# Rotary attention, first pass: tiles of two heads over two PSUM banks, rings of two and three

## The chip, the cores and the metric

One core of a Trainium2 chip runs the whole kernel. The metric is the time of one execution on the device in microseconds, as a median of several runs. The page of the profile and its trace come from one further execution.

## The reference

A block of a transformer is computed on four sequences of 1024 tokens with 128 features: a layer norm and rotary attention, a feed-forward block, a second attention with a relative bias, and the feed-forward block again, each added to the stream. The change touches the first of the four alone. Cut to what matters here:

```python
q, k, v = (qkv[0], qkv[1], qkv[2])           # 4 sequences x 16 heads x 1024 tokens x 8
q = _apply_rope(q, cos, sin)
k = _apply_rope(k, cos, sin)
att = jnp.einsum('bhqd,bhkd->bhqk', q, k) * scale
att = jnp.where(causal[None, None], att, -jnp.inf)
att = jax.nn.softmax(att, axis=-1)
out = jnp.einsum('bhqk,bhkd->bhqd', att, v)
```

## The kernel before

Rotary attention runs over 16 units (`UNITS`); a unit is four heads of one sequence. Queries and keys of a unit lie in `stack[i]` as bfloat16 parts, two heads side by side in the free direction and two in the partitions: even heads in rows 0 to 63, odd heads in rows 64 to 127 (`q_side`, `k_side`, lines 554 to 558).

**First pass** (`scores1`, line 775): it finds the maximum of each row of scores. TensorE writes scores with queries in the partitions, and VectorE takes maxima along the keys straight from PSUM (`banks`, line 717). The work of one head is cut into 9 tiles of one PSUM bank, 512 columns each (`FIRST_PASS`): two for the blocks on the diagonal, which begin with a matmul that adds the causal mask (line 782) and then have four products of 128 columns; one of four products of 128 columns, two of two products of 256, four of one product of 512. Four heads make 36 tiles (`TILES`), in an order that spreads the eight masked ones (`first_pass_order`). They go round a ring of three banks: tile n may be written when the maximum of tile n - 3 has been taken (`p1_max`, line 780).

**Second pass** (`scores2`, line 802): scores with keys in the partitions, minus the row maximum, which is already in the stack. ScalarE takes the exponential of each score block into SBUF (line 686), GpSimd zeroes the part above the diagonal where there is one (line 608), and TensorE multiplies with the values (`weighted`, line 809). A unit has twelve steps (`SECOND_PASS`, `STEPS`), pairs of a block of 512 queries and 128 keys. Steps 0, 4, 5, 6, 7 and 8 have 512 columns, steps 1 and 9 have 384, 2 and 10 have 256, 3 and 11 have 128. Each step has four score matmuls, one per head, that go round a ring of four banks (`psS`, `RING_2`). In the same ring stand the transposed output of a half of the queries (after steps 1 and 5) and the transposed maxima of the next unit (after step 8). `ring_free` (line 789) waits for whoever used the bank four places before.

**The order on TensorE** is written out by hand (`IN_A_STEP`): score of head 0, a place, score 1, a place, score 2, a place, score 3, a place, then the weighted values of the step before. `interleave` spreads the first-pass tiles of the coming units over the 48 places of a unit, in proportion to the columns of the steps: the tiles of unit u + 1 up to step 6 (`LATER` is 7), of unit u + 2 from step 7. `join_max` (line 726) joins the maxima at step 7; GpSimd splits them into three bfloat16 parts, TensorE transposes them after step 8 (line 836) and ScalarE scales them (line 700). At the start all tiles of unit 0 and the first of unit 1 (`EARLY`) run alone. ScalarE also copies the finished output from PSUM after steps 0 and 4 (line 669) and its transposed form before steps 2 and 6 (line 663).

The eight banks: 0, 1, 2 and 7 for the second pass, 3, 4, 5 for the first pass, 6 for the output.

Of the kernel before, what the change touches and what calls it, by code (L numbers as in the profile page):

```python
# [20 lines left out]
P = 128  # L21
B, T, D = 4, 1024, 128
NT = B * T // P
CH = 512
# [17 lines left out]
G4 = 4  # L42
UNITS = B * HEADS // G4
# [403 lines left out]
DIAGONALS = [([(qt, qt, 1, qt % TPC) for qt in range(lo, lo + TPC)], (TPC, 1, 0, lo, 1)) for lo in (0, TPC)]  # L447
# [3 lines left out]
FIRST_PASS = DIAGONALS + ONES + TWOS + FOURS  # L451
# [3 lines left out]
SECOND_PASS = [(qc, kt, max(0, kt * P - qc * CH)) for qc in range(T // CH) for kt in range((qc + 1) * TPC)]  # L455
STEPS = len(SECOND_PASS)
DIAG_STEPS = [s for s, (qc, kt, _) in enumerate(SECOND_PASS) if kt >= qc * TPC]
TILES = G4 * len(FIRST_PASS)


def first_pass_order():

    masked = [(f, h) for f in range(len(DIAGONALS)) for h in range(G4)]
    plain = [(f, h) for f in range(len(DIAGONALS), len(FIRST_PASS)) for h in range(G4)]
    order = []
    for n, tile in enumerate(masked):
        order += [tile] + plain[n * len(plain) // len(masked):(n + 1) * len(plain) // len(masked)]
    return order


ORDER_1 = first_pass_order()
RING = 3
RING_2 = 4
assert TILES % RING == 0


IN_A_STEP = (0, "place", 1, "place", 2, "place", 3, "place", "product")
SLOTS_1 = IN_A_STEP.count("place")
# [6 lines left out]
def interleave():  # L485

    weight = [CH - off + P for _, _, off in SECOND_PASS for _ in range(SLOTS_1)]
    order = list(range(LATER * SLOTS_1, STEPS * SLOTS_1)) + list(range(LATER * SLOTS_1))  # L490
    out, at, seen = [None] * len(weight), 0, 0
    for place in order:
        seen += weight[place]
        upto = -(-TILES * seen // sum(weight))
        out[place] = (at, upto)
        at = upto
    return out


PLACES = interleave()  # L500
# [23 lines left out]
def rope_attention(nc, g, block, f):  # L524
# [4 lines left out]
    with ExitStack() as c:  # L529
        sb = lambda name, shape, dt=F32: c.enter_context(nc.sbuf_tensor(name, shape, dt))  # L530
        sem = lambda name: g.ctx.enter_context(nc.semaphore(name))
        stack, vu, mx, m_all, mmax, mrest, mrow, oT, o_raw, rden = (
            g.stack, g.vu, g.mx, g.m_all, g.mmax, g.mrest, g.mrow, g.oT, g.o_raw, g.rden)
# [10 lines left out]

        g.o_norm = o_norm
        bank = lambda n, k=1: g.ps[:, n * CH:(n + k) * CH]
        psS = [bank(7), bank(0), bank(1), bank(2)]
        ps1 = [bank(RING + n) for n in range(RING)]
        psO = bank(6)

        def ring(kind, n):
# [2 lines left out]
        def q_side(i, h):  # L554
            return stack[i][(h % 2) * HALF:(h % 2 + 1) * HALF, 0, h // 2, :]

        def k_side(i, h):
            return stack[i][(h % 2) * HALF:(h % 2 + 1) * HALF, 1, h // 2, :]
# [156 lines left out]
        @block.vector  # L715
        def _(dve):
            def banks(u, lo, hi):
                for n in range(lo, hi):
                    f, h = ORDER_1[n]
                    tiles, w, kind, qt, step = FIRST_PASS[f][1]  # L720
                    dve.wait_ge(p1_done, u * TILES + (n + 1))
                    src = ps1[n % RING][:, 0:tiles * w * P].rearrange("p (t k) -> p t k", t=tiles)
                    dst = mx[:, kind, (h % 2) * 2 + h // 2, qt:qt + (tiles - 1) * step + 1:step]
                    dve.reduce_max(dst, src, AX.X).then_inc(p1_max, 1)  # L724

            def join_max(u):
                dve.wait_ge(p1_max, TILES * (u + 1))
                if u > 0:
                    dve.wait_ge(mmax3, u)
                dve.reduce_max(m_all[:, :], mx[:, :, :, :].rearrange("p k h q -> p (h q) k"), AX.X).then_inc(joined, 1)  # L730
                dve.wait_ge(joined, u + 1)

            def reciprocal(n):
                dve.wait_ge(o_in, n + 1)
                dve.reciprocal(rden[:, :, :], o_raw[:, :, :, HD_A]).then_inc(o_rden, 1)

            def half(u, first, ahead=True, after=True):
                for s in range(STEPS):
                    if ahead and s == LATER:
                        join_max(u + 1)  # L740
                    for slot in range(SLOTS_1):
                        if ahead if s < LATER else after:
                            banks(u + 1 if s < LATER else u + 2, *PLACES[s * SLOTS_1 + slot])
                        if slot == 0:
                            if s == 3 and not first:
                                reciprocal(u * 2 - 1)
                            if s == TPC + 3:
                                reciprocal(u * 2)
                    if not ahead and s == 5:
                        front_vector_stream(dve, g, f, False)  # L750
                    if not ahead and s == 8:
                        front_vector_normal(dve, f)

            dve.memset(mx[:, :, :, :], LOW).then_inc(mx_set, 1)
            dve.wait_ge(mx_set, 1)
            dve.wait_ge(g.ffn_in_place, 3)
            dve.memset(psO, 0.0).then_inc(o_cleared, 1)
            banks(0, 0, TILES)
            join_max(0)
            banks(1, 0, EARLY)  # L760
            half(0, True)
            for u in range(1, UNITS - 3):
                half(u, False)
            half(UNITS - 3, False)
            half(UNITS - 2, False, True, False)
            half(UNITS - 1, False, False, False)
            reciprocal(2 * UNITS - 1)

        @block.tensor
        def _(pe):  # L770
# [1 line left out]

                pe.wait_ge(st_loaded[i], n * (LOADS * 16))

            def scores1(u, i, lo, hi):
                for n in range(lo, hi):
                    f, h = ORDER_1[n]
                    products, diagonal = FIRST_PASS[f][0], f < len(DIAGONALS)
                    if not (isinstance(u, int) and u == 0 and n < RING):
                        pe.wait_ge(p1_max, u * TILES + (n + 1 - RING))  # L780
                    if diagonal:
                        pe.matmul(ps1[n % RING], g.identb[:, :], g.maskq[:, :], start=True, stop=False)
                    for qt, k0, w, col in products:
                        ins = pe.matmul(ps1[n % RING][:, col * P:(col + w) * P], q_side(i, h)[:, qt * P:(qt + 1) * P],  # L784
                                        k_side(i, h)[:, k0 * P:(k0 + w) * P], start=not diagonal,
                                        stop=not diagonal or qt == products[-1][0])
                    ins.then_inc(p1_done, 1)

            def ring_free(kind, n):
# [48 lines left out]
            def half(u, i, first, ahead=True, after=True, filled=0):  # L838
                pe.wait_ge(m_loaded, 32 * (u + 1))
                for s in range(STEPS):  # L840
                    place = 0
                    for what in IN_A_STEP:
                        if isinstance(what, int):
                            scores2(u, i, s, what)
                        elif what == "product" and s > 0:
                            weighted(u, i, s - 1, first)
                        elif what == "product" and not first:
                            weighted(u - 1, (i + 2) % 3, STEPS - 1, False)
                        elif what == "place":
                            if ahead and s < LATER:  # L850
                                scores1(u + 1, (i + 1) % 3, *PLACES[s * SLOTS_1 + place])
                            elif after and s >= LATER:
                                if s == LATER and place == 0:
                                    loaded((i + 2) % 3, filled)
                                scores1(u + 2, (i + 2) % 3, *PLACES[s * SLOTS_1 + place])
                            place += 1
                    if s == 1 and not first:
                        ring_free("out", u * 2 - 1)
                        o_transposed(u * 2 - 1, ring("out", u * 2 - 1))
                    if s == TPC + 1:  # L860
                        ring_free("out", u * 2)
                        o_transposed(u * 2, ring("out", u * 2))
                    if ahead and s == MAX_T:
                        max_transposed(u + 1)
                    if not ahead and s == 2:
                        pe.wait_ge(p1_max, UNITS * TILES)
                        front_tensor_att(pe, g, f)
                    if not ahead and s == 5:
                        front_tensor_projected(pe, g, f)
                    if not ahead and s == 9:  # L870
                        front_tensor_normal(pe, g, f)
# [6 lines left out]
            pe.wait_ge(g.consts, 3)  # L878
            loaded(0, 1)
            pe.wait_ge(g.ones_in[0], 32)  # L880
            scores1(0, 0, 0, TILES)
            pe.wait_ge(g.xnT_taken, NC)
            pe.wait_ge(g.v_in_place, NC)
            max_transposed(0)
# [1015 lines left out]
```

## Time and profile before

| what | value |
|---|---|
| median of 3 runs | 1844.21 us (1843.62 to 1846.1) |
| profiled execution | 1842.8 us |
| its span, first to last instruction | 1841.0 us |
| mean granted TensorE clock | 0.983 |
| busy in the span: TensorE, VectorE, ScalarE, GpSimd | 95%, 67%, 61%, 33% |

The units of rotary attention fill the stretch from about 112 to 540 us. The times of instructions are counted from the start of the span. A busy share of TensorE is no measure of its speed: matmuls are pipelined and each is shown with its latency, so the starts are read rather than the lengths. A line of the order of time stands for a run of like instructions, with their count behind it; the bracket names what ended the idle time before it.

### The profile page before, as it was taken

The page shows a single profiled execution, that of the slowest core. Times are in us where ns is not written, and L with a number is a line of the kernel's source. Part 1 is how long each engine was busy: PE and PEld are TensorE (multiplying, and loading weights), DVE is VectorE, ACT ScalarE, POOL GpSimd, SP SyncE. Part 2 cuts the span into 40 slices and gives each one's busy share as a digit, 9 for nine tenths or more (in the row PEclk, how much of TensorE's full clock was granted, in tenths as well). Part 3 has the DMA queues.
Part 4 walks back from the last instruction along what each step waited for, and adds up shares of the span by engine and source line. Part 5 has one row for each costly group of instructions (what it writes and reads, how often), then busy time and mean ns, then how long its engine had stood idle before and what let it go on. Part 6 is the DMA issues. An engine that isn't in the chain of part 4 may idle for free. (4 is left out here: it accounts for less than half of the span.)

```text
span 1841.0 us, 35195 instructions
## 1 busy us (share of the span) xinstructions
PE 1747.0 (95%) x11897; PEld 939.3 (51%) x11897; DVE 1239.4 (67%) x3009; ACT 1115.0 (61%) x2607; POOL 613.9 (33%) x955
## 2 busy tenths in 40 slices
PE   6789999999988889999999999999999999999888
PEld 3323333333334456666666666666666666666543
DVE  6888888888827756666666666666566666666564
ACT  5448788887873365566566566566566566566422
POOL 6613322332332233333333333333333333333311
PEclk9779999999999999999999999999999999999999
DMA  4501111111101100000000000000000000000011
GB/s 125 158 2 46 39 32 46 46 32 39 29 27 46 41 21 12 13 24 12 13 24 13 14 23 12 18 19 13 22 15 12 24 13 12 24 13 13 19 40 41
DMA packets 57152, 54.62 MB, mean 30 GB/s; under 512 B 7570, under 2 KB 50354, under 8 KB 56982
## 3 DMA queue, kind: packets, MB, share of 16 engines
q1 hardware_dynamic: 56566, 51.18, 9.6%
q8 instruction: 97, 1.59, 0.4%
q10 hardware_dynamic: 416, 1.25, 0.2%
q14 instruction: 73, 0.60, 0.1%
HBM read 36.84 MB, written 11.56 MB: 26 GB/s over the span
## 5 line engine op out<-in xcount | busy, mean ns | idle before, releaser
L1532 POOL TENSOR_SCALAR room<-room,b_rden 128x256 f32<-128x256 f32 (+7 forms) x512 | 376.5, 749 | 720.0 <-DVE b_rden L1620 720.0
L1566 ACT ACTIVATE room<-room,b_neg_max 128x256 f32<-128x256 f32 (+7 forms) x512 | 394.0, 772 | 246.9 <-DVE b_neg_max L1613 246.9
L1613 DVE CUSTOM_DVE_ANT_0 room<-ps,band 128x256 f32<-128x256 f32 (+7 forms) x512 | 359.9, 754 | 151.5 <-PE ps L1721 106.2
L724 DVE TENSOR_REDUCE row_max<-ps 128x1 f32<-128x512 f32 (+2 forms) x576 | 361.2, 682 | 58.8 <-PE ps L784 55.7
L686 ACT ACTIVATE probs<-ps 128x512 f32<-128x512 f32 (+3 forms) x768 | 320.9, 506 | 66.3 <-PE ps L806 63.3
L1730 PE MATMUL ps<-identf,room 128*128 128x128 f32 x2304 | 316.1, 280 | 11.6 <-ACT pair_qk L1556 2.0
L1730 PEld LDWEIGHTS ps<-identf,room 128*128 128x128 f32 x2304 | 252.9, 141 | 108.8 <-issue 56.6
L1721 PE MATMUL ps<-pair_qk 64*128 64x512 f32 (+3 forms) x1536 | 292.8, 507 | 2.8 <-DVE b_neg_max L1613 2.8
L1630 DVE COPY probsT<-ps 128x256 f32<-128x256 f32 (+2 forms) x256 | 137.0, 540 | 106.1 <-PE ps L1730 106.1
L784 PE MATMUL ps<-stack 64*128 64x128 bf16 (+2 forms) x1280 | 182.6, 274 | 8.4 <-DVE row_max L724 5.6
L806 PE MATMUL ps<-stack 64*128 64x512 bf16 (+3 forms) x768 | 180.6, 330 | 1.5 <-ACT probs L686 0.6
L1721 PEld LDWEIGHTS ps<-pair_qk 64*128 64x128 f32 x1536 | 130.2, 187 | 101.1 <-issue 87.8
L608 POOL TENSOR_SCALAR_AFFINE_SELECT probs<-probs 128x256 f32<-128x256 f32 x256 | 103.0, 408 | 186.7 <-ACT probs L686 184.0
L822 PE MATMUL ps<-probs,v_unit 128*9 128x512 f32 (+3 forms) x1536 | 159.9, 488 | 2.9 <-POOL probs L608 2.5
L1699 PE MATMUL ps<-x_normT,w_pair 128*128 128x512 f32 x256 | 140.1, 631 | 0.0
L1630 DVE COPY room<-ps 128x384 f32<-128x384 f32 (+1 forms) x128 | 79.8, 624 | 69.1 <-PE ps L1730 69.1
L1577 ACT COPY probsT<-ps 128x384 f32<-128x384 f32 x192 | 95.3, 496 | 50.9 <-PE ps L1730 47.0
L784 PEld LDWEIGHTS ps<-stack 64*128 64x128 bf16 x1280 | 75.8, 97 | 73.1 <-DVE row_max L724 38.7
L806 PEld LDWEIGHTS ps<-stack 64*128 64x128 bf16 x768 | 56.5, 94 | 100.6 <-ACT probs L686 80.0
L1566 ACT ACTIVATION_READ_ACCUMULATOR room<-room,b_neg_max 128x1 f32 x512 | 97.4, 190 | 0.0
L1556 ACT ACTIVATE pair_qk<-ps 128x512 f32<-128x512 f32 x64 | 37.6, 587 | 94.3 <-PE ps L1699 94.3
L1758 PE MATMUL ps<-probsT,room 128*64 128x256 f32 (+1 forms) x768 | 84.8, 364 | 0.6 <-DVE room L1636 0.6
(181 smaller groups left out, 1933.6 us busy)
## 6 DMA issues: line engine op xcount, KB each, us to landing
band<-bias_rows_dram SPq DMA_DIRECT2D x64, 128.0 KB, 2.1
stack<-qk_parts_dram SPq DMA_DIRECT2D x64, 96.0 KB
qk_parts_dram<-room SPq DMA_DIRECT2D x6, 768.0 KB, 4.8
stack<-qk_parts_dram SPq DMA_DIRECT2D x64, 64.0 KB
bias_rows_dram<-bias_rows_once_dram SPq DMA_DIRECT2D x16, 192.0 KB, 3.8
w_pair<-L_attn_b_Wq SPq DMA_DIRECT2D x33, 64.0 KB, 1.9
w_pair<-L_attn_b_Wk SPq DMA_DIRECT2D x33, 64.0 KB, 2.0
w_pair<-L_attn_b_Wv SPq DMA_DIRECT2D x33, 64.0 KB, 2.0
```

What stands on the lines that cost most here:

```text
L686: act.activation(pt[s % 3][:, h, off:CH], ring("scores", u * (G4 * STEPS) + G4 * s + h)[:, off:CH], ACT.Exp, scale=float(HD_A) ** -0.5).th ...
L724: dve.reduce_max(dst, src, AX.X).then_inc(p1_max, 1)
L784: ins = pe.matmul(ps1[n % RING][:, col * P:(col + w) * P], q_side(i, h)[:, qt * P:(qt + 1) * P], k_side(i, h)[:, k0 * P:(k0 + w) * P], sta ...
L806: pe.matmul(ring("scores", n)[:, off:CH], k_side(i, h)[:, kt * P:(kt + 1) * P], q_side(i, h)[:, qc * CH + off:(qc + 1) * CH], start=True, ...
L822: ins = pe.matmul(psO[32 * h:32 * h + VW, off:CH], vu[i][:, kt, h, :], pt[s % 3][:, h, off:CH], start=kt == 0, stop=kt == last)
L1532: pool.tensor_scalar(p, p, rden[:, slot, k, h:h + 1], 1.0, ALU.mult, ALU.mult).then_inc(norm_done, 1)
L1566: act.activation(p, p, ACT.Exp, bias=mneg[:, slot, k, h:h + 1], scale=-1.0, accum_out=den[:, slot, k, h:h + 1]).then_inc(exp_done, 1)
L1613: dve.tensor_tensor_reduce(out=sc[slot][:, h, lo:lo + w], in0=psS[h][:, lo:lo + w], in1=band[par][:, h, T - w:T], scale=1.0, scalar=-LOW, ...
L1630: dve.tensor_copy(dst, src[:, 0:len(blocks) * P].rearrange("p (h n q) -> p h n q", h=h1 - h0 + 1, q=P)).then_inc(dve_out, 1)
L1699: ins = pe.matmul(dst, w3[:, k // 2, :], x, start=True, stop=True)
L1721: ins = pe.matmul(psS[h][:, at + lo:at + hi], qk[par][rows, 0, qt * P:(qt + 1) * P], qk[par][rows, 1, lo:hi], start=True, stop=True)
L1730: ins = pe.transpose(dst[:, n * P:(n + 1) * P], sc[slot][:, h, lo + b * P:lo + (b + 1) * P], g.identf[:, :])
```

## The change

A first-pass tile now covers two heads, an even and an odd one, in two neighbouring banks. TensorE fills both banks, first both masks where the tile lies on the diagonal, then the products of one head, then those of the other; which head goes first follows the place in the step (`start_half`). VectorE takes the maxima of both heads with one instruction over 1024 columns. There are 18 tiles a unit instead of 36. They go round a ring of two (four banks), and the ring of the second pass has three banks instead of four: 7, 0 and 1.

```diff
-TILES = G4 * len(FIRST_PASS)
+TWOS_1 = 2 * len(FIRST_PASS)
...
-RING = 3
-RING_2 = 4
-assert TILES % RING == 0
+RING = 2
+RING_2 = 3
+assert TWOS_1 % RING == 0
...
-        psS = [bank(7), bank(0), bank(1), bank(2)]
-        ps1 = [bank(RING + n) for n in range(RING)]
+        psS = [bank(7), bank(0), bank(1)]
+        ps1 = [bank(2 + 2 * n, 2) for n in range(RING)]
...
-                    f, h = ORDER_1[n]
+                    f, x = ORDER_1[n]
                     tiles, w, kind, qt, step = FIRST_PASS[f][1]
-                    dve.wait_ge(p1_done, u * TILES + (n + 1))
-                    src = ps1[n % RING][:, 0:tiles * w * P].rearrange("p (t k) -> p t k", t=tiles)
-                    dst = mx[:, kind, (h % 2) * 2 + h // 2, qt:qt + (tiles - 1) * step + 1:step]
+                    dve.wait_ge(p1_done, u * TWOS_1 + (n + 1))
+                    src = ps1[n % RING].rearrange("p (h t k) -> p h t k", h=2, t=tiles)
+                    dst = mx[:, kind, x:G4:2, qt:qt + (tiles - 1) * step + 1:step]
                     dve.reduce_max(dst, src, AX.X).then_inc(p1_max, 1)
...
-            def scores1(u, i, lo, hi):
+            def scores1(u, i, lo, hi, start_half=0):
                 for n in range(lo, hi):
-                    f, h = ORDER_1[n]
+                    f, x = ORDER_1[n]
                     products, diagonal = FIRST_PASS[f][0], f < len(DIAGONALS)
-                    if not (isinstance(u, int) and u == 0 and n < RING):
-                        pe.wait_ge(p1_max, u * TILES + (n + 1 - RING))
+                    if not (u == 0 and n < RING):
+                        pe.wait_ge(p1_max, u * TWOS_1 + (n + 1 - RING))
+                    halves = [ps1[n % RING][:, k * CH:(k + 1) * CH] for k in range(2)]
                     if diagonal:
-                        pe.matmul(ps1[n % RING], g.identb[:, :], g.maskq[:, :], start=True, stop=False)
-                    for qt, k0, w, col in products:
-                        ins = pe.matmul(ps1[n % RING][:, col * P:(col + w) * P], q_side(i, h)[:, qt * P:(qt + 1) * P],
-                                        k_side(i, h)[:, k0 * P:(k0 + w) * P], start=not diagonal,
-                                        stop=not diagonal or qt == products[-1][0])
+                        for k in range(2):
+                            pe.matmul(halves[k], g.identb[:, :], g.maskq[:, :], start=True, stop=False)
+                    for k in (start_half, 1 - start_half):
+                        h = 2 * x + k
+                        for qt, k0, w, col in products:
+                            ins = pe.matmul(halves[k][:, col * P:(col + w) * P], q_side(i, h)[:, qt * P:(qt + 1) * P],
+                                            k_side(i, h)[:, k0 * P:(k0 + w) * P], start=not diagonal,
+                                            stop=not diagonal or qt == products[-1][0])
                     ins.then_inc(p1_done, 1)
...
-                                scores1(u + 1, (i + 1) % 3, *PLACES[s * SLOTS_1 + place])
+                                scores1(u + 1, (i + 1) % 3, *PLACES[s * SLOTS_1 + place], 1 - place % 2)
...
-                                scores1(u + 2, (i + 2) % 3, *PLACES[s * SLOTS_1 + place])
+                                scores1(u + 2, (i + 2) % 3, *PLACES[s * SLOTS_1 + place], 1 - place % 2)
```

`first_pass_order`, `interleave` and the waits on `p1_max` count in tiles of two heads in the same way.

## Rows read from the trace of the kernel before

**Rows 1.** Windows: one unit; busy us (instructions) per engine, then clock, DMA share, GB/s.

```profile
323.49:350.47 26.98, 26.31 (x245) 9.12 (x241) 23.23 (x40) 21.82 (x54) 8.09 (x23) 1.00 0.14 40
```

**Rows 2.** TensorE in order of time, one unit: start, us, line, what, count [idle <-releaser].

```profile
328.92 0.39 PE L806 MATMUL ps<-stack 64*128 64x512 bf16 x1
...
332.03 1.05 PE L822 MATMUL ps<-probs,v_unit 128*9 128x512 f32 x8
...
333.60 0.28 PE L806 MATMUL ps<-stack 64*128 64x256 bf16 x2
...
335.76 0.28 PE L806 MATMUL ps<-stack 64*128 64x128 bf16 x4
...
336.19 0.62 PE L822 MATMUL ps<-probs,v_unit 128*9 128x256 f32 x8
...
336.74 0.39 PE L806 MATMUL ps<-stack 64*128 64x512 bf16 x1
...
338.70 0.39 PE L806 MATMUL ps<-stack 64*128 64x512 bf16 x2
...
340.65 1.04 PE L822 MATMUL ps<-probs,v_unit 128*9 128x512 f32 x8
...
342.22 0.39 PE L806 MATMUL ps<-stack 64*128 64x512 bf16 x1
...
343.19 1.05 PE L822 MATMUL ps<-probs,v_unit 128*9 128x512 f32 x8
...
344.17 0.39 PE L806 MATMUL ps<-stack 64*128 64x512 bf16 x1
...
344.49 0.39 PE L782 MATMUL ps<-mask_query_key,identb 128*128 128x512 bf16 x1
...
344.81 0.23 PE L784 MATMUL ps<-stack 64*128 64x128 bf16 x1
...
346.06 0.39 PE L784 MATMUL ps<-stack 64*128 64x128 bf16 x4 [0.34 <-DVE row_max L724]
...
347.36 0.39 PE L806 MATMUL ps<-stack 64*128 64x512 bf16 x1
...
350.47 0.26 PE L836 MATMUL ps<-identb,max_parts 128*96 128x128 bf16 x1
...
350.66 0.34 PE L806 MATMUL ps<-stack 64*128 64x384 bf16 x2
...
350.83 0.38 PE L784 MATMUL ps<-stack 64*128 64x256 bf16 x2
...
353.10 0.29 PE L806 MATMUL ps<-stack 64*128 64x256 bf16 x2
```

**Rows 3.** Groups by line and shape over 11 units: exponentials; busy, mean ns | idle before.

```profile
L686 ACT ACTIVATE probs<-ps 128x512 f32<-128x512 f32 x264 | 138.1, 611 | 18.6 <-PE ps L806 17.3
...
L686 ACT ACTIVATE probs<-ps 128x256 f32<-128x256 f32 x87 | 27.5, 385 | 10.1 <-PE ps L806 10.1
...
L686 ACT ACTIVATE probs<-ps 128x128 f32<-128x128 f32 x88 | 18.5, 280 | 11.3 <-PE ps L806 10.8
```

**Rows 4.** ScalarE in order of time, the same unit.

```profile
331.73 1.70 ACT L686 ACTIVATE probs<-ps 128x384 f32<-128x384 f32 x4
...
339.56 2.12 ACT L686 ACTIVATE probs<-ps 128x512 f32<-128x512 f32 x4
...
342.64 4.20 ACT L686 ACTIVATE probs<-ps 128x512 f32<-128x512 f32 x8
```

**Rows 5.** VectorE in order of time, the same unit.

```profile
337.20 4.87 DVE L724 TENSOR_REDUCE row_max<-ps 128x1 f32<-128x512 f32 x8 [0.21 <-PE ps L784]
...
344.60 0.38 DVE L730 TENSOR_REDUCE row_max_joined<-row_max 128x32 f32<-128x128 f32 x1
...
345.31 0.69 DVE L724 TENSOR_REDUCE row_max<-ps 128x4 f32<-128x512 f32 x1 [0.33 <-PE ps L784]
```

**Rows 6.** ScalarE in order of time, the last unit.

```profile
528.43 7.52 ACT L686 ACTIVATE probs<-ps 128x512 f32<-128x512 f32 x16 [0.39 <-PE ps L806]
```

More of the change, by code:

```diff
@@ L457 @@
 DIAG_STEPS = [s for s, (qc, kt, _) in enumerate(SECOND_PASS) if kt >= qc * TPC]
-TILES = G4 * len(FIRST_PASS)
+TWOS_1 = 2 * len(FIRST_PASS)
 def first_pass_order():
-    masked = [(f, h) for f in range(len(DIAGONALS)) for h in range(G4)]
-    plain = [(f, h) for f in range(len(DIAGONALS), len(FIRST_PASS)) for h in range(G4)]
+    masked = [(f, x) for f in range(len(DIAGONALS)) for x in range(2)]
+    plain = [(f, x) for f in range(len(DIAGONALS), len(FIRST_PASS)) for x in range(2)]
     order = []
@@ L493, in interleave @@
         seen += weight[place]
-        upto = -(-TILES * seen // sum(weight))
+        upto = -(-TWOS_1 * seen // sum(weight))
         out[place] = (at, upto)
@@ L718, in banks @@
                 for n in range(lo, hi):
-                    f, h = ORDER_1[n]
+                    f, x = ORDER_1[n]
                     tiles, w, kind, qt, step = FIRST_PASS[f][1]
-                    dve.wait_ge(p1_done, u * TILES + (n + 1))
-                    src = ps1[n % RING][:, 0:tiles * w * P].rearrange("p (t k) -> p t k", t=tiles)
-                    dst = mx[:, kind, (h % 2) * 2 + h // 2, qt:qt + (tiles - 1) * step + 1:step]
+                    dve.wait_ge(p1_done, u * TWOS_1 + (n + 1))
+                    src = ps1[n % RING].rearrange("p (h t k) -> p h t k", h=2, t=tiles)
+                    dst = mx[:, kind, x:G4:2, qt:qt + (tiles - 1) * step + 1:step]
                     dve.reduce_max(dst, src, AX.X).then_inc(p1_max, 1)
             def join_max(u):
-                dve.wait_ge(p1_max, TILES * (u + 1))
+                dve.wait_ge(p1_max, TWOS_1 * (u + 1))
                 if u > 0:
@@ L757, in _ @@
             dve.memset(psO, 0.0).then_inc(o_cleared, 1)
-            banks(0, 0, TILES)
+            banks(0, 0, TWOS_1)
             join_max(0)
@@ L865, in half @@
                     if not ahead and s == 2:
-                        pe.wait_ge(p1_max, UNITS * TILES)
+                        pe.wait_ge(p1_max, UNITS * TWOS_1)
                         front_tensor_att(pe, g, f)
@@ L880, in _ @@
             pe.wait_ge(g.ones_in[0], 32)
-            scores1(0, 0, 0, TILES)
+            scores1(0, 0, 0, TWOS_1)
             pe.wait_ge(g.xnT_taken, NC)
```

## The prediction

> **What bounds the kernel now.** The change touches the rotary attention alone, so the first view is the table by windows over one unit (four heads of one batch) in steady running. A unit takes 26.98 us; TensorE shows 26.31 us busy at a granted clock of 1.00 (the 2.4 GHz level), VectorE 23.23, ScalarE 21.82 [rows 1]. No engine is far below the others, so shares can't decide; order must.
>
> The second view is TensorE's order of time in one unit. A unit has twelve steps, s0 to s11, each begun by its first second-pass score; ten of them start at: s0 328.92, s2 333.60, s3 335.76, s4 336.74, s5 338.70, s6 342.22, s7 344.17, s8 347.36, s9 350.66, s10 353.10 us [rows 2]. A step is four scores, with first-pass tiles in the places between, and a block of products (the weighted values of the step before). I add up what TensorE itself must do. The two row halves (even and odd heads) run beside each other: in s9 two scores, of both halves, start at 350.66, and the first-pass products that stand between them in the program only at 350.83 [rows 2]. So a stretch of scores costs the columns of the fuller half by 2.4 GHz (512 columns 0.21 us), and each change to another kind of matmul costs 0.1: score at 344.17, mask at 344.49, next product at 344.81, so 0.32 per mask and 0.32 for a score before it [rows 2]. A product block of 512 columns takes 0.98 (343.19 to 344.17), of 256 columns 0.55 (336.19 to 336.74), so 0.215 per 128 columns: 0.77 and 0.34 for 384 and 128 [rows 2]. By this count s6 needs 0.85 + 0.1 + 0.98 = 1.93, and took 1.95; s9 needs 2.41 and took 2.44; s7 needs 2.57 and took 3.19, with a wait for VectorE's maximum at 346.06 [rows 2]. Over the unit the count gives 24.9 us of work and about 2.0 of waits. TensorE is the bound, waits for VectorE come next.
>
> **What the change removes.** Per unit 36 tiles of one bank become 18 of two. Eight masks that stood alone become four pairs: each pair has one change of kind less on either side, 0.1 + 0.1, four times, so 0.8 us. The two heads of a tile always lie in different halves, so halves balance: summing the fuller half over the stretches between changes of kind (20 before, 16 after) gives 9.81 us before and 8.21 after, 1.6 us less. TensorE's need falls from 24.9 to 22.5.
>
> By the Trainium skill, page "TensorE: Matmul & The Clock Gate", section "Part 3: Packing small matmuls — row/col tiling", matmuls start in strict program order even across row groups. By that the same stretches would be 10.99 us before and 9.07 after, so 0.3 us a unit more to gain from the alternation that the new order of halves brings, 4 us in all where TensorE alone decides (the first rival below would be 1807). The trace differs: the second score of s9 starts 0.17 us ahead of products that precede it in the program [rows 2].
>
> VectorE: 36 maxima of 512 columns, eight in 4.87 us back to back, so 0.60 each (0.69 alone) [rows 5]. A maximum of 1024 columns costs at most 1.20, if nothing is saved; the low end takes the joined maximum's 0.38 for 128 columns, though from SBUF [rows 5]: (0.69 - 0.38) / 384 is 0.8 ns a column, so 0.60 + 0.41 = 1.0. I take 1.13, nearer to the rows of the same operand. Eighteen are then 20.3 us instead of 21.6.
>
> **What the change adds.** Two waits. First, a tile may be written when the whole reduction of the tile two before has ended (before: three before, half as long). I placed the 18 tiles in the steps (s0 one, s1 two, s2 and s3 one, s4 and s5 two, s6 one, s7 to s9 two, s10 and s11 one) and let VectorE take 1.13 each: TensorE meets an unfinished one only in s5 (0.4 and 0.15 us) and s8 (0.3), each time ahead of a score that waits longer for another reason. Taken at nothing; up to 0.4 us a unit if a maximum costs 1.20 and that cover is thin.
>
> Second, and this decides: the ring of the second pass shrinks from four banks to three, so the fourth score of a step takes the bank of the first score of the *same* step, and must wait until its exponential has ended (before: the fourth of the step before). In TensorE's queue behind that wait stand the last place, the whole product block and the next step's scores; ScalarE has only the second and third score in hand until then, VectorE waits for the tile in the last place. A loop: score to exponential 0.42 us (342.22 to 342.64 [rows 2, 4]), exponential 0.61 [rows 3], wake-up 0.06 (a maximum ends at 345.31 + 0.69, the waiting matmul starts at 346.06 [rows 2, 5]). So the fourth score can't start before 1.09 us into a step of 512 columns, and the step not end before 1.09 + 0.31 + product. For 256 columns the start is 0.11 earlier: 0.31 + 0.385 + 0.06 = 0.76; for 128: 0.26 + 0.28 + 0.06 = 0.60 [rows 3]. Only tile work that stands ahead of the fourth score hides this, and in most steps that is 0.2 to 0.6 us.
>
> Step by step, after against before:
> - s0 + s1: ScalarE runs through (four exponentials, the copy of the output), its first exponential of s1 starts at 331.73 and ends about 332.28 [rows 4]. The fourth score then starts 332.34, the product 332.60; it was 332.03 [rows 2]. +0.57.
> - s2: 0.76 + 0.21 + 0.77 = 1.74 for 2.16: -0.42 (a mask and a maximum's wait gone).
> - s3: 0.60 + 0.15 + 0.55 = 1.30 for 0.98: +0.32.
> - s4: 1.09 + 0.21 (tile in the last place) + 0.31 + 0.34 = 1.95 for 1.96: 0.
> - s5: first exponential 339.56 to 340.2 behind the copy [rows 4]; fourth score, 0.21 tile, 0.31: product at 340.78 for 340.65 [rows 2]: +0.13.
> - s6: 1.09 + 0.31 + 0.98 = 2.38 for 1.95: +0.43.
> - s7: TensorE's own need, 0.32 + 0.21 + 0.32 + 0.85 + 0.1 + 0.98 = 2.78 for 3.19: -0.41.
> - s8: 2.38 + 0.19 (transposed maxima, 350.47 to 350.66 [rows 2]) = 2.57 for 3.30: -0.73.
> - s9: 0.26 + 0.21 + 0.32 + 0.75 + 0.1 + 0.98 = 2.62 for 2.44: +0.18.
> - s10 + s11: 1.74 + (0.60 + 0.27 + 0.1 + 0.55) = 3.26 for 26.98 - (353.10 - 328.92) = 2.80 [rows 1, 2]: +0.46.
>
> Sum +0.53, a unit of 27.5 us. About 13.6 such units (the last two carry fewer tiles): +7.2. In the last two units ScalarE sets the pace, 16 exponentials in 7.52 us without a gap, 1.9 us a step [rows 6]. There the loop's 2.38 costs about 0.5 in every step of 512 columns and 0.3 in narrower ones, and no tile gives anything back: s7 to s11 of the first, +1.4, and its s0 to s6 as above, +1.0; twelve steps of the second, +4. Together +6.5. Ahead of the units, 51 banks of maxima alone become 26 tiles: 51 x 0.60 against 26 x 1.13, -1.2, given back where two masks and eight products between two maxima take longer than 1.13; I take -0.5, between -1.2 and +1.5. Total +13.2: the profiled execution, 1842.8 us (span 1841.0), becomes 1856; it stands 1.4 below the median of 1844.2, so 1857 for the median.
>
> **Rivals.**
> - Faster (0.17): the loop is hidden, because the exponential of the first score starts early enough or tile work fills the 1.09 us; then TensorE's lower need decides, with waits as now: 22.5 + 2.0 = 24.5 us a unit, 2.4 less, 13.6 times: 1811. For it: TensorE is the bound today. Against it: four steps hold one tile or none ahead of the fourth score. It decides from the point where at least 0.9 us of tile work stands there. Partly hidden, anything between 1811 and 1840.
> - The two cancel (0.14): the gains of s2, s7, s8 (1.56) and the losses (2.09) are of one size; a quarter less loss and the result is within 0.2%, 1841 to 1848.
> - Slower still (0.14): the wait on two banks is not covered, because a tile is ready only when both banks are, VectorE starts late and TensorE finds it unfinished: 0.4 to 1.0 us a unit more, 1863 to 1871.
> - That halves don't overlap in a tile as they do now would be worth 0.2 us a tile; the rows at 350.66 speak against it, and I fold it into the last.
>
> **How the numbers follow.** Forecast 0.55 (1848 to 1863), and the three rivals 0.17, 0.14, 0.14. Two tenths of a per cent, 3.7 us, is about what a measurement of this kernel can tell. Slower by more: 0.55 + 0.14 - 0.01 = 0.68; within: 0.14; faster: 0.18. The range takes the upper rival in and the milder half of the lower: 1833 to 1872.
>
> **What would show it.** Right: in the order of time of the changed kernel the fourth score of s3, s6 and s10 starts 0.05 to 0.06 us behind the end of that step's first exponential; s6 is about 2.4, s8 about 2.6; ScalarE has gaps in the last two units; pairs of masks stand 0.21 apart; a maximum of 1024 columns takes 1.1 to 1.2 and VectorE's busy time falls by a microsecond a unit. Wrong: fourth scores that start freely, units near 24.5, or waits for VectorE ahead of most tiles.

## The result, and the profile after

| | before | after | ratio |
|---|---|---|---|
| median | 1844.37 us | 1865.79 us (1863.25 to 1868.38) | 1.0115 [1.0097, 1.0133] |
| profiled execution | 1842.8 us | 1867.56 us | |
| its span | 1841.0 us | 1865.8 us | |
| mean granted TensorE clock | 0.983 | 0.979 | |

The changed kernel is slower by 21.4 us; the forecast was 13.2 us more of the profiled execution, 1857 for the median, in a range of 1833 to 1872. Two of its four executions had a clock of 0.981 to 0.982 and took 1863.25 and 1864.02; the other two had 0.978 to 0.979 and took 1867.56 and 1868.38, the profiled one among them. So some 4 us of the profiled span go with the clock, and the last stretch of the attention, shown further down, is where.

The first view is the table by windows for one unit of the changed kernel (length, then busy time and instructions of TensorE, its weight loads, VectorE, ScalarE and GpSimd, then clock, DMA share, GB/s); it answers to [rows 1].

```profile
330.22:358.11 27.89, 25.94 (x245) 8.19 (x242) 21.77 (x22) 22.00 (x54) 8.15 (x22) 1.00 0.14 38
```

A unit grew from 26.98 to 27.89 us at the same full clock. VectorE's busy time fell by 1.5 us (23.23 to 21.77), in 22 instructions instead of 40, and the unit is longer all the same. The groups of the page name the new wait (busy us, mean ns | idle us before, releaser). First the second-pass scores of the kernel before, then three groups of the changed one:

```profile
L806 PE MATMUL ps<-stack 64*128 64x512 bf16 (+3 forms) x768 | 180.6, 330 | 1.5 <-ACT probs L686 0.6
```

```profile
L724 DVE TENSOR_REDUCE row_max<-ps 128x2 f32<-128x1024 f32 (+2 forms) x288 | 337.7, 1217 | 95.6 <-PE ps L788 95.6
L686 ACT ACTIVATE probs<-ps 128x512 f32<-128x512 f32 (+3 forms) x768 | 323.5, 502 | 73.8 <-PE ps L810 73.1
...
L810 PE MATMUL ps<-stack 64*128 64x512 bf16 (+3 forms) x768 | 179.3, 333 | 31.1 <-ACT probs L686 25.1
```

TensorE's second-pass scores (L810, before L806) sat idle 1.5 us in the whole span before and wait 31.1 us now, 25.1 of it for exponentials, while VectorE and ScalarE sit idle for TensorE. TensorE's order of time, the second half of the unit from s6 (350.32) to s9 (358.30), answers to [rows 2]:

```profile
350.32 0.39 PE L810 MATMUL ps<-stack 64*128 64x512 bf16 x2
...
351.39 0.39 PE L810 MATMUL ps<-stack 64*128 64x512 bf16 x1 [0.25 <-ACT probs L686]
351.71 1.05 PE L826 MATMUL ps<-probs,v_unit 128*9 128x512 f32 x8
352.69 0.39 PE L810 MATMUL ps<-stack 64*128 64x512 bf16 x1
353.01 0.60 PE L784 MATMUL ps<-mask_query_key,identb 128*128 128x512 bf16 x2
353.55 0.41 PE L788 MATMUL ps<-stack 64*128 64x128 bf16 x8
...
355.50 0.39 PE L810 MATMUL ps<-stack 64*128 64x512 bf16 x1
...
356.60 0.40 PE L788 MATMUL ps<-stack 64*128 64x256 bf16 x4 [0.27 <-DVE row_max L724]
...
357.13 1.05 PE L826 MATMUL ps<-probs,v_unit 128*9 128x512 f32 x8
358.11 0.26 PE L840 MATMUL ps<-identb,max_parts 128*96 128x128 bf16 x1
358.30 0.33 PE L810 MATMUL ps<-stack 64*128 64x384 bf16 x1
```

ScalarE in the same stretch, which answers to [rows 4]:

```profile
350.74 2.06 ACT L686 ACTIVATE probs<-ps 128x512 f32<-128x512 f32 x4
353.11 0.60 ACT L686 ACTIVATE probs<-ps 128x512 f32<-128x512 f32 x1 [0.31 <-PE ps L810]
354.19 1.57 ACT L686 ACTIVATE probs<-ps 128x512 f32<-128x512 f32 x3 [0.48 <-PE ps L810]
```

The fourth score of s6 starts at 351.39, 1.07 us into the step. The first of the four exponentials that begin at 350.74 takes about 0.6, so it ended some 0.05 before. The products stand behind that score, so s6 lasts 2.37 us (350.32 to 352.69) where it lasted 1.95. ScalarE, which went through s6 and s7 in 4.20 us without a gap [rows 4], now has gaps of 0.31 and 0.48.

The lengths of all steps of one unit, from the first score of a step to the first of the next:

| step | before | forecast | after |
|---|---|---|---|
| s0 + s1 | 4.68 | 5.25 | 5.25 |
| s2 | 2.16 | 1.74 | 1.73 |
| s3 | 0.98 | 1.30 | 1.30 |
| s4 | 1.96 | 1.95 | 1.97 |
| s5 | 3.52 | 3.65 | 3.76 |
| s6 | 1.95 | 2.38 | 2.37 |
| s7 | 3.19 | 2.78 | 2.81 |
| s8 | 3.30 | 2.57 | 2.80 |
| s9 | 2.44 | 2.62 | 2.65 |
| s10 + s11 | 2.80 | 3.26 | 3.25 |
| unit | 26.98 | 27.5 | 27.89 |

**Where the 24.8 us of span lie**, by the transposed maxima that end step 8 of each unit: up to the first of them -0.2 (103.11 to 102.92); the next period +0.5; thirteen steady periods of 27.89 where they took 26.98 (one of them 27.17), +11.7; the period after them, in which the tiles run out, +2.7 (24.51 to 27.20); from there to the first matmul of the feed-forward block +9.0; all the rest +1.1. The stretch of the +9.0 in both kernels (before first), and two parts of it after:

```profile
510.07:541.62 31.55, 26.49 (x222) 8.66 (x218) 3.63 (x16) 26.22 (x70) 12.88 (x29) 1.00 0.09 31
```

```profile
524.75:565.30 40.55, 32.80 (x221) 10.82 (x218) 3.64 (x16) 26.81 (x69) 12.71 (x28) 0.86 0.07 24
...
533.60:537.00 3.40, 3.40 (x15) 0.98 (x15) 0.00 (x0) 1.14 (x4) 0.81 (x2) 0.51 0.03 5
543.90:550.70 6.80, 6.14 (x24) 2.88 (x24) 0.90 (x3) 2.74 (x7) 0.00 (x0) 0.50 0.00 0
```

The clock was 1.00 here before and is 0.86 after: it falls to the 1.2 GHz level three times (3.4, 6.8 and 3.4 us; the third begins at 564.4, so 2.5 us of it lie behind the stretch). TensorE's order of time at the end of that stretch shows the loop without tiles, and a product block under the lower clock ahead of it:

```profile
533.92 1.90 PE L826 MATMUL ps<-probs,v_unit 128*9 128x512 f32 x8
...
552.25 0.60 PE L810 MATMUL ps<-stack 64*128 64x512 bf16 x3
553.32 0.39 PE L810 MATMUL ps<-stack 64*128 64x512 bf16 x1 [0.47 <-ACT probs L686]
553.64 1.04 PE L826 MATMUL ps<-probs,v_unit 128*9 128x512 f32 x8
554.62 0.60 PE L810 MATMUL ps<-stack 64*128 64x512 bf16 x3
```

The step at 552.25 takes 2.37 us, with a wait of 0.47 for the first exponential; ScalarE needed 1.9 a step [rows 6]. Under the lower clock eight products took 1.90 instead of 1.04.

### The profile page after: what moved, and what is told of

Its sections match the earlier page's. It is cut to its first block and busy times, and to the rows that moved or that the text cites. A ratio compares the mean times of both kernels' runs of the same rounds, so it can differ in the third digit from the quotient of the medians.

```text
span 1865.8 us, 34907 instructions
## 1 busy us (share of the span) xinstructions
PE 1739.2 (93%) x11897; PEld 925.0 (50%) x11897; DVE 1215.3 (65%) x2721; ACT 1118.1 (60%) x2607; POOL 613.1 (33%) x955
## 5 line engine op out<-in xcount | busy, mean ns | idle before, releaser
L724 DVE TENSOR_REDUCE row_max<-ps 128x2 f32<-128x1024 f32 (+2 forms) x288 | 337.7, 1217 | 95.6 <-PE ps L788 95.6
L810 PE MATMUL ps<-stack 64*128 64x512 bf16 (+3 forms) x768 | 179.3, 333 | 31.1 <-ACT probs L686 25.1
L810 PEld LDWEIGHTS ps<-stack 64*128 64x128 bf16 x768 | 52.4, 93 | 179.9 <-ACT probs L686 149.5
L788 PE MATMUL ps<-stack 64*128 64x128 bf16 (+2 forms) x1280 | 127.2, 274 | 14.5 <-DVE row_max L724 13.5
L788 PEld LDWEIGHTS ps<-stack 64*128 64x128 bf16 x1280 | 54.4, 97 | 64.3 <-DVE row_max L724 30.4
```

The lines of the kernel that those rows point to most:

```text
L788: ins = pe.matmul(halves[k][:, col * P:(col + w) * P], q_side(i, h)[:, qt * P:(qt + 1) * P], k_side(i, h)[:, k0 * P:(k0 + w) * P], start=n ...
L810: pe.matmul(ring("scores", n)[:, off:CH], k_side(i, h)[:, kt * P:(kt + 1) * P], q_side(i, h)[:, qc * CH + off:(qc + 1) * CH], start=True, ...
```

## The experiments

Each ratio is to the kernel before, run on the same chip; unit and steps are of the same unit as in the table above.

| kernel | median, us | ratio to before | unit | s5 | s6 | s7 | s8 |
|---|---|---|---|---|---|---|---|
| before | 1844 | 1 | 26.98 | 3.52 | 1.95 | 3.19 | 3.30 |
| after | 1865.79 | 1.0115 [1.0097, 1.0133] | 27.89 | 3.76 | 2.37 | 2.81 | 2.80 |
| e1_ring3_alone | 1876.82 | 1.0180 [1.0163, 1.0197] | 28.76 | 3.52 | 2.37 | 3.19 | 3.30 |
| e2_single_tiles_4banks | 1857.89 | 1.0078 [1.0061, 1.0094] | 27.81 | 3.45 | 2.37 | 2.61 | 3.00 |
| e3_half_maxima | 1852.05 | 1.0034 [1.0021, 1.0046] | 27.65 | 3.76 | 2.37 | 2.81 | 2.56 |
| e4_no_alternation | 1864.43 | 1.0106 [1.0089, 1.0123] | 27.91 | 3.76 | 2.37 | 2.83 | 2.78 |
| f1_product_ahead_all | 1867.76 | 1.0119 [1.0100, 1.0137] | 27.97 | 3.51 | 1.74 | 2.62 | 3.10 |
| f2_product_ahead_7 | 1840.49 | 0.9980 [0.9971, 0.9990] | 26.38 | 3.35 | 1.74 | 2.62 | 3.10 |
| f3_before_product_ahead_7 | 1839.44 | 0.9975 [0.9964, 0.9986] | 26.56 | 3.59 | 1.73 | 2.62 | 3.33 |
| f4_single_tiles_product_ahead_7 | 1849.20 | 1.0018 [1.0007, 1.0029] | 26.96 | 3.28 | 1.74 | 2.62 | 3.32 |
| g1_product_ahead_6 | 1838.37 | 0.9969 [0.9958, 0.9980] | 26.32 | 3.35 | 1.74 | 2.62 | 3.04 |
| g2_before_product_ahead_3 | 1831.90 | 0.9939 [0.9925, 0.9953] | 26.18 | 3.52 | 1.73 | 2.62 | 3.30 |

### The ring of three alone

```diff
 # kernel before
-RING_2 = 4
+RING_2 = 3
...
-        psS = [bank(7), bank(0), bank(1), bank(2)]
+        psS = [bank(7), bank(0), bank(1)]
```

> The kernel before with one thing of the change alone: the second pass has three banks instead of four (bank 2 stays unused). Tiles of one head, ring of three, as before. Theory A, the wait of a step's fourth score for the step's first exponential costs the time: steps 0, 1, 3, 6 and 10 grow as they do in the changed kernel (+0.1, +0.6, +0.3, +0.4, +0.4 us, 1.8 in sum), and VectorE's waits of steps 5, 7 and 8 shrink by 0.6 to 0.8 in return; a unit takes 27.9 to 28.2 us instead of 26.98, and the last two units lose what they lose in the changed kernel (about 11 us): 1868 to 1873 us in all. Theory B, the two-bank tiles and their ring of two cost the time and three banks of scores are enough: the unit stays within 0.2 us of 26.98, 1844 to 1848 us.

The unit takes 28.76 us, 1.78 more than before: more than the whole change costs. s6 to s8 in TensorE's order of time (s7 starts at 330.83, s8 at 334.02):

```profile
329.54 0.39 PE L806 MATMUL ps<-stack 64*128 64x512 bf16 x1 [0.25 <-ACT probs L686]
329.85 1.05 PE L822 MATMUL ps<-probs,v_unit 128*9 128x512 f32 x8
330.83 0.39 PE L806 MATMUL ps<-stack 64*128 64x512 bf16 x1
...
332.72 0.39 PE L784 MATMUL ps<-stack 64*128 64x128 bf16 x4 [0.34 <-DVE row_max L724]
```

s6 is 2.37, as after: the wait comes with the ring and needs no pairs. The 0.42 us more in s6 don't shorten VectorE's wait in s7: it is 0.34 here as it was at 346.06 [rows 2], because the maximum that is waited for is of a tile written within s7 itself. So time lost to the ring isn't given back by shorter waits for VectorE, where I had reckoned with some of that.

### Single tiles in four banks, with the ring of three

```diff
 # kernel before
-RING = 3
-RING_2 = 4
+RING = 4
+RING_2 = 3
...
-        psS = [bank(7), bank(0), bank(1), bank(2)]
-        ps1 = [bank(RING + n) for n in range(RING)]
+        psS = [bank(7), bank(0), bank(1)]
+        ps1 = [bank(2 + n) for n in range(RING)]
```

> The same split of the banks as in the changed kernel (four for the first pass, three for the second), but tiles of one head as before, in a ring of four, with one maximum per bank. What differs from the changed kernel is the pairing alone. Theory A: the losses of steps 0, 1, 3, 6 and 10 are there (1.8 us), VectorE's waits are smaller than with three banks, masks cost what they cost before; a unit of 27.5 to 28.0 us, so pairing as such gains or loses under 0.4 us a unit; 1860 to 1870 us. Theory B (the pairs are what costs): the unit falls below 27.2 us, 1850 us or less. If pairing is a clear gain that the ring hides, the unit is over 28.2 us.

The same banks as in the changed kernel, without pairs: 27.81 us a unit, where pairs take 27.89. While the ring's wait decides, two heads to a tile are worth nothing in a unit. The spans are 10.4 us apart all the same (1855.4 and 1865.8): single tiles in four banks are 3.6 ahead by the second transposed maxima (131.42 for 135.01), thirteen periods make 1.0, the last stretch 4.5, and what follows it 1.2. What makes e2 better than e1 is the fourth bank of the first pass (s7 2.61 for 3.19, s8 3.00 for 3.30). The last stretch of e2 has the same ring of three:

```profile
520.06:556.11 36.05, 28.09 (x222) 8.89 (x218) 3.64 (x16) 26.75 (x69) 12.72 (x28) 1.00 0.08 28
```

36.05 us at a clock of 1.00, against 31.55 before and 40.55 after. So the ring costs 4.5 there, and 4.5 more came where the clock fell. Three more kernels with a ring of three do the same work in the same order in this stretch, which has no tiles, and its length follows the granted clock:

| kernel | granted clock | length, us |
|---|---|---|
| e2_single_tiles_4banks | 1.00 | 36.05 |
| e1_ring3_alone | 0.95 | 37.49 |
| e3_half_maxima | 0.91 | 38.88 |
| after | 0.86 | 40.55 |
| e4_no_alternation | 0.79 | 41.47 |

### Maxima of half the length

```diff
 # kernel after
-                    src = ps1[n % RING].rearrange("p (h t k) -> p h t k", h=2, t=tiles)
+                    src = ps1[n % RING].rearrange("p (h t k) -> p h t k", h=2, t=tiles)[:, :, :, 0:w * P // 2]
```

> The changed kernel, but each maximum reads only the first half of each key range (512 of 1024 columns), so the row maxima are wrong and VectorE's part is halved; all waits stay. Theory A: only what steps 5 and 8 wait for VectorE goes, 0.12 + 0.25 us, so a unit takes 27.5 us instead of 27.89 and the whole about 1860 us. Theory B (waiting for two-bank maxima is the cost): the unit falls to 26.9 us or below, 1851 us or less.

This kernel leaves out the second half of each range of keys, so its maxima are not those of the rows. With VectorE's work on the tiles about halved (a mean of 687 ns a maximum for 1217) the unit takes 27.65. Only s8 moved, from 2.80 to 2.56. VectorE of the changed kernel in s7 and s8:

```profile
354.08 1.23 DVE L724 TENSOR_REDUCE row_max<-ps 128x8 f32<-128x1024 f32 x1 [1.47 <-PE ps L788]
355.22 0.24 DVE L735 RECIPROCAL rden<-o_raw 128x16 f32<-128x16 f32 x1
355.38 3.42 DVE L724 TENSOR_REDUCE row_max<-ps 128x8 f32<-128x1024 f32 x3
```

Three maxima in 3.42 are 1.14 each. The first of the three ends at about 356.52, and the tile of s8 starts at 356.60 after its wait of 0.27. With half the length that wait is gone. All other losses of the unit stay, so VectorE's pace is not their cause. The time of 1852.05 also holds a shorter stretch of maxima ahead of the units (the first transposed maxima at 96.38 for 102.92), so it is no measure of the loop.

### The order of the halves

```diff
 # kernel after, two places
-    scores1(u + 1, (i + 1) % 3, *PLACES[s * SLOTS_1 + place], 1 - place % 2)
+    scores1(u + 1, (i + 1) % 3, *PLACES[s * SLOTS_1 + place])
```

> The changed kernel, but every tile begins with its even head, so the order of halves no longer follows the place. If matmuls of different row halves run past each other, as read from the trace of the kernel before, the order hardly matters: the unit stays within 0.1 us of 27.89, 1865 us. If they start strictly in program order, the stretches of scores would grow from 9.07 to 9.87 us by their columns, 0.8 us a unit: up to 28.5 us where nothing hides it, 1873 us or so.

27.91 us against 27.89, and 1864.43 against 1865.79 with overlapping runs: which head of a tile goes first makes no difference that these runs show. In s7, where no wait of the ring could hide one, it is 0.02 (2.83 for 2.81).

### The products ahead of the fourth score

The ring's wait is covered if work stands ahead of the fourth score. The block of products doesn't need that score; I moved it ahead, first in all steps of the changed kernel, then in seven.

```diff
 # f1, f2: kernel after; f3: kernel before; f4: e2
+PRODUCT_AHEAD = (0, "place", 1, "place", 2, "place", "product", 3, "place")
+AHEAD_IN = tuple(range(12))              # f1
+AHEAD_IN = (0, 1, 3, 5, 6, 7, 8)         # f2, f3, f4
...
-                    for what in IN_A_STEP:
+                    for what in PRODUCT_AHEAD if s in AHEAD_IN else IN_A_STEP:
```

> The changed kernel with one move in TensorE's order, in all twelve steps: the block of products stands ahead of the fourth score instead of behind the last place. If the fourth score's wait is what costs (theory A), 0.98 us of products now lie where TensorE waited 0.4 to 0.6 us; steps 0, 1, 3, 5, 6 and 8 shrink by 0.2 to 0.5 us each. In steps 9 and 10 the products need the exponentials and the zeroing of a fourth score that was issued only after the products of the step before, so these may grow by 0.3 us. Unit 26.3 to 26.9 us instead of 27.89, about 1848 us. Theory D, the wait only moves from the fourth score to the products, which need the fourth exponential of the step before: unit 27.6 us or more.

> As the run before, but the products stand ahead of the fourth score only in steps 0, 1, 3, 5, 6, 7 and 8, and behind it in 2, 4, 9, 10 and 11. Theory A: steps 0, 1, 3, 5, 6 and 8 lose 0.3, 0.3, 0.25, 0.4, 0.3 and 0.2 us, nothing is lost in 9 and 10: unit 26.0 to 26.5 us, and the last two units win 4 us: 1835 to 1843 us, at or below the kernel before. Theory D: 27.5 us or more a unit, 1860 us.

> The kernel before (ring of four banks for scores, tiles of one head in a ring of three) with the same move in the same seven steps. Theory A: with four banks the fourth score hardly waits, so the move wins little: unit 26.8 to 27.1 us, 1842 to 1846 us. If the move is good for another reason (products earlier, exponentials fed more evenly) it wins here as much as in the changed kernel: 25.5 us a unit, 1825 us.

> The split of the banks of the change (four for the first pass, three for scores) with tiles of one head, and the same move in the same seven steps. Without the ring's wait TensorE's own need should show again, and with it the pairs' saving: single tiles need up to 2.4 us more of TensorE in a unit. Theory A expects 26.5 to 27.0 us a unit here, 0.3 to 0.7 more than with pairs; if pairing is worth nothing on TensorE, the two are equal.

f1 gains in seven steps (0.63 in s6, 1.7 in sum) and loses as much in the others: s3 1.88 (after: 1.30), s10 2.02 (1.73), s11 2.11 (1.52), a unit of 27.97. TensorE's order of time in s10 and s11 of f1 (s11's first score is at 336.92, beside the fourth score of s10, the first of the three at 336.91):

```profile
335.58 0.28 PE L812 MATMUL ps<-stack 64*128 64x256 bf16 x1 [0.26 <-ACT probs L688]
...
336.91 0.34 PE L812 MATMUL ps<-stack 64*128 64x256 bf16 x3
337.67 0.23 PE L812 MATMUL ps<-stack 64*128 64x128 bf16 x1 [0.42 <-ACT probs L688]
338.24 0.62 PE L828 MATMUL ps<-probs,v_unit 128*9 128x256 f32 x8 [0.34 <-POOL probs L610]
```

The moved fourth score comes at the end of its step. In a ring of three its bank is that of the next step's third score; in a narrow step that score is soon due and waits for the late exponential (0.26 in s10, 0.42 in s11), and the products of s11 wait 0.34 for the zeroing that follows the exponential. Where the next step is wide there is more time for both; that it isn't always enough, s8 shows below.

f2 keeps the move to the seven steps where it helps: 26.38 us a unit, 1.51 less than after, and faster than the kernel before by 0.2%. TensorE in s6 and s7 of f2:

```profile
312.35 0.39 PE L812 MATMUL ps<-stack 64*128 64x512 bf16 x2
...
313.10 1.04 PE L828 MATMUL ps<-probs,v_unit 128*9 128x512 f32 x8
314.08 0.39 PE L812 MATMUL ps<-stack 64*128 64x512 bf16 x2
```

The products start 0.75 into s6 where they started 1.39 into it after (351.71), and no wait stands in the step, which is over at 314.08. Banks, tiles, maxima and exponentials are those of the changed kernel, and 1.5 of the unit go away once work stands in the wait.

f3, the same move in the kernel before, gives 26.56 (0.42 less than before): 0.57 in s7 (3.19 to 2.62), where the products now cover the wait for VectorE of 346.06 [rows 2], and 0.21 each in s0 and s6, with 0.48 of it lost again in s1. So part of the move's gain has nothing to do with the ring of three. f4, with single tiles in four banks, gives 26.96; f2 differs from it by the pairs alone, so pairs are worth 0.58 a unit once the ring's wait is covered, 7.5 us in thirteen units. The medians are 8.7 us apart (1849.20 and 1840.49), but f4's executions go with their clock, 1843.16 to 1844.95 at 0.984 and more and 1847.38 to 1849.88 at 0.982 and less, so that is no measure of the pairs alone.

### Fewer steps

```diff
 # g1: as f2; g2: as f3
-AHEAD_IN = (0, 1, 3, 5, 6, 7, 8)
+AHEAD_IN = (0, 1, 3, 5, 6, 7)            # g1
+AHEAD_IN = (0, 6, 7)                     # g2
```

> The changed kernel with the products ahead of the fourth score in steps 0, 1, 3, 5, 6 and 7 only: step 8, which grew from 2.80 to 3.10 us with them ahead, gets its old order back. If the steps are independent, 0.3 us a unit less than with seven steps: 26.1 us and 1836 us. If step 8 grew because VectorE's backlog from step 7 lands there, it stays at 3.1 us: 26.4 us and 1840 us.

> The kernel before (four banks of scores, single tiles in a ring of three) with the products ahead of the fourth score only where that run gained: steps 0, 6 and 7. If the steps are independent: 1.43 + 1.73 + 2.62 us in them and the others as before, 26.0 us a unit, 1831 us. If VectorE's backlog passes to the next step, the gain of step 7 comes back in step 8 or 1: 26.4 us or more, 1837 us.

g1 leaves out s8, which was 3.10 in f2 for 2.80 after; it gained only 0.06 there (3.04), so the move in s8 itself is not what makes s8 long. TensorE in s8 of g1, whose first score is the second of the two at 316.48:

```profile
316.48 0.39 PE L812 MATMUL ps<-stack 64*128 64x512 bf16 x2
...
317.56 0.39 PE L812 MATMUL ps<-stack 64*128 64x512 bf16 x1 [0.25 <-ACT probs L688]
```

The third score of s8 waits for the exponential of s7's fourth score, which the move in s7 made late, and f2 has the same wait of 0.25 there. So it is the ring again, as in s10 and s11 of f1, and not VectorE's backlog. g1's median of 1838.37 is the best of the kernels with pairs. g2 takes the kernel before with the move in the three steps that gained by it: 1831.90 us, faster than both kernels, 0.9939 [0.9925, 0.9953]. Its s6 and s7:

```profile
309.94 1.04 PE L824 MATMUL ps<-probs,v_unit 128*9 128x512 f32 x8
310.91 0.39 PE L808 MATMUL ps<-stack 64*128 64x512 bf16 x2
...
312.32 1.05 PE L824 MATMUL ps<-probs,v_unit 128*9 128x512 f32 x8
313.30 0.39 PE L808 MATMUL ps<-stack 64*128 64x512 bf16 x1
```

s7 is 2.62 (310.91 to 313.53 by its own scores; the one at 313.30 is its fourth), with no wait for VectorE. Gains of 0.21 (s0), 0.21 (s6) and 0.57 (s7), less 0.21 lost in s1, are 0.78 of the 0.80 by which the unit is shorter; the thirteen steady periods are 10.3 of the 12.0 us. With the move in seven steps the two kernels can't be told apart (f3 1839.44, f2 1840.49, with overlapping intervals); each with the fewer steps tried for it, the kernel before is ahead, 1831.90 for g1's 1838.37.

## Why the forecast went as it did

**What bounds, and the new loop: right.** In s0 to s3, s5, s6, s10 and s11 the fourth score starts 0.05 to 0.06 us behind the end of the step's first exponential; before it was up to 0.57 ahead of it. It starts 1.07 into a step of 512 columns (s6; the floor worked out was 1.09), 0.75 with 256 (0.76), 0.60 with 128 (0.60). Eight of the ten rows of the table are within 0.03 of the forecast. e1 shows that the ring alone does it, f2 that work placed in the wait undoes it.

**The number.** 1865.79 lies beyond the 1848 to 1863 that stood for the forecast's own mechanism, in the band of the third rival (1863 to 1871). That rival's mechanism accounts for some 3 us of it (0.23 in thirteen units). So the range holds the result by the width added for another reason, and that is luck. The loop came as worked out in most steps of a unit; the sum was 11.6 us short by the terms that follow.

**The first added wait, "Taken at nothing": wrong.** It cost 0.23 us a unit in s8. I had placed the unfinished maximum there "ahead of a score that waits longer for another reason". That score does wait until about 1.09 into the step (356.59), but the tile stands ahead of it and starts only at 356.60, so its 0.22 of work come behind the wait instead of under it. A reciprocal of 0.24 between the maxima, which I had not placed, takes its share. e3 removes the wait and gives 2.56; the forecast was 2.57.

**s5, +0.13: mis-sized, +0.24.** Its first exponential ends 0.1 later in the step than I took. In s4 the pair of masks now stands ahead of the third score, and ScalarE's four exponentials take 2.17 where four without a gap take 2.06 (350.74). e3 leaves s5 at 3.76, so VectorE isn't the cause. e2 has the same ring with tiles of one head, and one mask ahead of the fourth score of s4; ScalarE in that step:

```profile
341.12 2.06 ACT L686 ACTIVATE probs<-ps 128x512 f32<-128x512 f32 x4 [0.59 <-PE ps L806]
```

There the gap is absent, s5's first exponential ends 1.51 into the step where it ends 1.60 into it after, and s5 is 3.45. So the delay comes with the tile of two heads in s4; whether by its second mask or by its earlier place was not tried apart.

These two make 0.34 of the 0.38 by which a unit is longer than forecast, some 4.4 us in 13 units.

**The last two units, "+6.5": mis-sized, +11.7.** The ring's part is near the forecast: the period in which the tiles run out, +2.7, and e2's last stretch with the same ring at full clock, +4.5, are 7.2 together. The other 4.5 came with the granted clock, which I had not in the sum. Before it fell to the 1.2 GHz level TensorE had waits of about half a microsecond in each step; but e2 has these waits too and kept the 2.4 GHz level in that stretch, and executions of the same kernel differ by 4.3 us (means of 1863.25 and 1864.02, and of 1867.56 and 1868.38) with their clock. So the clock's part is measured, over five kernels with the same work in that stretch, and why it falls in one execution and not in another stays open. The +1.1 of the rest goes with the third fall: from the first matmul of the feed-forward block to the end, the four profiled executions with such a fall there (after, f1, f2, f4) took 1300.5 to 1301.1 us, and the other eight 1298.0 to 1299.5. Ahead of the units I had -0.5; the first second-pass score, which stands behind the 26 tiles, starts 0.3 later (112.57 to 112.88).

**What the change removes.** A pair of masks takes 0.60 (353.01), where one took 0.39 at 344.49 [rows 2], so the second costs its columns and no change of kind, and VectorE's busy time fell by 1.5 us (worked out: 1.3); a joined maximum took 1.14 in a row (taken: 1.13). The 2.4 us a unit by which TensorE's need was to fall did not show as time: pairs are worth nothing in a unit while the ring decides (e2), and 0.58 when it is covered (f4 against f2). The gains of s2, s7 and s8, sized rightly for s2 and s7, I had put down to the pairs; e2 shows that s7 and part of s8 come from the fourth bank of the first pass, whatever the tile's shape.

**The rivals.** The loop is not hidden and the two don't cancel, so the first two fall; the third, waits for VectorE left uncovered, holds in one step of twelve and for 0.23 instead of 0.4 to 1.0. Halves of a tile that don't overlap, the fourth, are not seen: a joined tile of eight products of 128 columns takes 0.23 to the score behind it (353.55 to 353.78), about the time of four, as 512 columns take 0.21 in the pair of masks (0.60 for 0.39).

**The rule on order.** With the order of halves fixed, a unit took 27.91 us for 27.89. The Trainium skill, page "TensorE: Matmul & The Clock Gate", section "Part 3: Packing small matmuls — row/col tiling", says that matmuls start in strict program order. By that, as an estimate from its rule, the fuller-half sums would go from 9.07 to 9.87 and the unit be 0.8 longer where nothing hides it. The trace disagrees: a half's matmul doesn't wait for the start of the other half's that stands ahead of it, as the score at 350.66 shows [rows 2] and s7 of the kernel with the fixed order, 2.83 us for 2.81.

## What to carry to other kernels

When a ring of buffers is cut, look for the point at which an instruction starts to wait for its own step: write down the latency of that loop (write, wake-up, read, wake-up) and count the work that stands ahead of the waiting instruction in its queue, step by step; where it is less than the latency, the difference was lost in full here, and a saving elsewhere on the engine didn't show. Then look what may be moved ahead of the waiting instruction: moving the block of products in seven of the twelve steps was worth 25 us here, some 4.5 of it in the clock, and in three steps it was worth 12 in the kernel that had no such wait by design. What is moved back makes its reader late, so look at the next step too: in a narrow one, and here in s8, the wait came back there. A wait that is "covered" by a later one on the same engine is covered only if nothing stands between the two.

## What the runs showed that was not expected

- The granted clock of a stretch with short waits in every step may fall or not: the executions of the changed kernel lie 4.3 us of 1866 apart with their clock, and five kernels with the same work in that stretch had 0.79 to 1.00 in it.
- More time between a step and the next doesn't shorten a wait for VectorE when the tile that is waited for is written within the step (0.34 us in s7 with and without 0.42 us more in s6).
- One maximum over two banks saves little against two over one: 1.14 against 2 x 0.60 us in a row [rows 5].
